# Own terms of two neighbour rounds made elsewhere in a graph network kernel

## What was changed

The own product of round one (16 to 32 features) becomes a ninth and tenth step of the node blocks in phase two: TensorE makes it, ScalarE keeps it with the bias in `own_fm`. In round one VectorE adds it to the neighbour product (`join`) before ScalarE's relu. The next round's own term comes out of the same product as the rows for the neighbours, with W2_l and W2_r side by side (`s_w2`, 32 columns); VectorE adds it to x1 at once. The blocks have 4, 4, 4, 4, 3, 3, 3 tiles in place of 4, 4, 4, 4, 4, 2, 3.

```diff
-TILES_OF = [4, 4, 4, 4, 4, 2, 3]
+TILES_OF = [4, 4, 4, 4, 3, 3, 3]
-READY = [17, 33, 50, 66, 83, 91, NCH - 1]
-START = [0, 15, 31, 47, 64, 80, 89]
+READY = [17, 33, 50, 66, 79, 91, NCH - 1]
+START = [0, 15, 31, 47, 64, 76, 89]
-STEPS = (6, 9)
+STEPS = (6, 10)
...
+        own_fm = agg[0:D_SAGE, 0, :]
...
# ScalarE, node_step
+                if j == 9:
+                    act.wait_ge(sg["own"], b + 1)
+                    nc.scalar.activation(own_fm[:, block_cols(b)], ps_node[0:D_SAGE, 0:w], ACT.Identity,
+                                         bias=s_b1[:, :]).then_inc(sg["held"], 1)
# ScalarE
             def relu(k, b):
-                w = TILES_OF[b] * P
-                act.wait_ge(sg["pre"], k + 1)
-                nc.scalar.activation(h_fm[:, block_cols(b)], ps_pre[k % 2][0:D_SAGE, 0:w], ACT.Relu,
-                                     bias=s_b1[:, :]).then_inc(sg["h"], 1)
+                act.wait_ge(sg["joined"], k + 1)
+                nc.scalar.activation(h_fm[:, block_cols(b)], h_fm[:, block_cols(b)], ACT.Relu,
+                                     bias=zero[0:D_SAGE, :]).then_inc(sg["h"], 1)
# TensorE, node_step
-                        pe.wait_ge(nb["x1f"], b)
+                        pe.wait_ge(sg["held"], b)
...
+                if j == 8:
+                    pe.wait_ge(nb["x1f"], b + 1)
+                    mm(ps_node[0:D_SAGE, 0:w], s_w1r[:, :], x1_fm[:, cols], start=True, stop=True).then_inc(sg["own"], 1)
# TensorE, sage_first
-                pe.wait_ge(nb["x1f"], NB)
-                wait(pe, sg["h"], k - 1)
+                wait(pe, sg["joined"], k - 1)
                 pe.wait_ge(sg["aggd"], k + 1)
-                mm(y, s_w1r[:, :], x1_fm[:, block_cols(b)], start=True, stop=False)
-                mm(y, s_w1l[:, :], aggd[k % 2][:, 0:w], start=False, stop=True).then_inc(sg["pre"], 1)
+                mm(ps_pre[k % 2][0:D_SAGE, 0:w], s_w1l[:, :], aggd[k % 2][:, 0:w],
+                   start=True, stop=True).then_inc(sg["pre"], 1)
# TensorE, sage_second
-                    last = mm(ps_y[k % 2][:, j * D_NODE:(j + 1) * D_NODE], h_fm[:, at:at + P], s_w2l[:, :],
+                    last = mm(ps_y[k % 2][:, 2 * j * D_NODE:2 * (j + 1) * D_NODE], h_fm[:, at:at + P], s_w2[:, :],
                               start=True, stop=True)
# TensorE, own_rows
-                for t in range(NT):
-                    mm(ps_y[0][:, t * D_NODE:(t + 1) * D_NODE], h_fm[:, t * P:(t + 1) * P], s_w2r[:, :],
-                       start=False, stop=False)
# VectorE
+            def join(k, b):
+                cols = block_cols(b)
+                dve.wait_ge(sg["held"], b + 1)
+                dve.wait_ge(sg["pre"], k + 1)
+                v.tensor_tensor(h_fm[:, cols], ps_pre[k % 2][0:D_SAGE, 0:TILES_OF[b] * P], own_fm[:, cols],
+                                ALU.add).then_inc(sg["joined"], 1)
...
             def keep_t2(k, b):
-                v.tensor_copy(t2_em[:, lo:lo + n, :], ps_y[k % 2][:, 0:n * D_NODE]
-                              .rearrange("p (j d) -> p j d", d=D_NODE)).then_inc(sg["x1"], 1)
+                v.tensor_copy(t2_em[:, rows, :], both[:, :, 0, :])
+                v.tensor_tensor(x1_em[:, rows, :], x1_em[:, rows, :], both[:, :, 1, :], ALU.add).then_inc(sg["x1"], 1)
# VectorE, first_pass, between the means of step n and keep_t2 of step n - 2
+                    for k in ranks_at(0, n - 1):
+                        join(k, RANK[0][k])
```

More of the change, by code:

```diff
@@ L68 @@
           [("s_w1l", SROWS, D_SAGE), ("s_w1r", D_NODE, D_SAGE), ("eyes", SROWS, D_NODE)] +
-          [(n, D_SAGE, D_NODE) for n in ("s_w2l", "s_w2r")] +
+          [("s_w2", D_SAGE, 2 * D_NODE)] +
           [(n, 1, D_NODE) for n in ("dec_b1", "s_b2")] +
@@ L146, in build @@
         eyes = W["eyes"]
-        s_w1l, s_w1r, s_b1, s_w2l, s_w2r, s_b2 = (W[n] for n in ("s_w1l", "s_w1r", "s_b1", "s_w2l", "s_w2r", "s_b2"))
+        s_w1l, s_w1r, s_b1, s_w2, s_b2 = (W[n] for n in ("s_w1l", "s_w1r", "s_b1", "s_w2", "s_b2"))
         w1_bd_all = sb("w1_bd", [P, 3, P])
@@ L300, in build @@
                         "dec own x1 x1t x1f rows inverted")
-        sg = sems("sg", "in0 in1 in2 weighed even odd zeroed aggd pre h tab x1 rows stored parts own out_ready")
+        sg = sems("sg", "in0 in1 in2 weighed even odd zeroed aggd pre h tab x1 rows stored parts own held joined out_ready")
         s_final = sem("s_final")
@@ L1219, in sage_first @@
                 w = TILES_OF[b] * P
-                y = ps_pre[k % 2][0:D_SAGE, 0:w]
-                pe.wait_ge(nb["x1f"], NB)
-                wait(pe, sg["h"], k - 1)
+                wait(pe, sg["joined"], k - 1)
                 pe.wait_ge(sg["aggd"], k + 1)
-                mm(y, s_w1r[:, :], x1_fm[:, block_cols(b)], start=True, stop=False)
-                mm(y, s_w1l[:, :], aggd[k % 2][:, 0:w], start=False, stop=True).then_inc(sg["pre"], 1)
+                mm(ps_pre[k % 2][0:D_SAGE, 0:w], s_w1l[:, :], aggd[k % 2][:, 0:w],
+                   start=True, stop=True).then_inc(sg["pre"], 1)
             def sage_second(k, b):
@@ L1797, in place_windows @@
                     dve.wait_ge(sg[done], windows_before(n + 1, p, side))
+            def join(k, b):
[4 more added lines that the diff above has]
+                                ALU.add).then_inc(sg["joined"], 1)
             def keep_t2(k, b):
-                n, lo = TILES_OF[b], FIRST_TILE[b]
+                rows = slice(FIRST_TILE[b], FIRST_TILE[b] + TILES_OF[b])
+                both = ps_y[k % 2][:, 0:2 * TILES_OF[b] * D_NODE].rearrange("p (j s d) -> p j s d", s=2, d=D_NODE)
                 dve.wait_ge(sg["tab"], k + 1)
-                v.tensor_copy(t2_em[:, lo:lo + n, :], ps_y[k % 2][:, 0:n * D_NODE]
-                              .rearrange("p (j d) -> p j d", d=D_NODE)).then_inc(sg["x1"], 1)
+                v.tensor_copy(t2_em[:, rows, :], both[:, :, 0, :])
+                v.tensor_tensor(x1_em[:, rows, :], x1_em[:, rows, :], both[:, :, 1, :], ALU.add).then_inc(sg["x1"], 1)
             def first_pass():
@@ L1833, in sage_round @@
                         mean_in(k, k)
+                        join(k, k)
                     if k:
@@ L1941, in pack @@
              "eyes": sides(np.eye(D_NODE, dtype=np.float32)), "s_w1r": w["W1_r"], "s_b1": w["sage_b1"],
-             "s_w2l": w["W2_l"], "s_w2r": w["W2_r"], "s_b2": w["sage_b2"],
+             "s_w2": np.concatenate([w["W2_l"], w["W2_r"]], axis=1), "s_b2": w["sage_b2"],
              "gam_stack": np.concatenate([w["edge_enc_g"], w["edge_blk_g"][0]]),
```

## The program it belongs to

```python
def _sage_conv(x, edge_index, W_l, b, W_r, num_nodes):
    src, dst = (edge_index[0], edge_index[1])
    msg_sum = jax.ops.segment_sum(x[src], dst, num_segments=num_nodes)
    deg = jax.ops.segment_sum(jnp.ones((edge_index.shape[1],), x.dtype), dst, num_segments=num_nodes)
    agg = msg_sum / jnp.maximum(deg, 1.0)[:, None]
    return agg @ W_l + b + x @ W_r

x = _layernorm(x + _L0_gnn_ref(x, edge_attr_8, src, dst, ...), axis=-1)     # 16 features, called x1 below
h = jax.nn.relu(_sage_conv(x, edge_index, W1_l, b1, W1_r, n))                # 16 -> 32
out = _sage_conv(h, edge_index, W2_l, b2, W2_r, n)                          # 32 -> 16
x = _layernorm(x + out, axis=-1)
```

## The kernel as it stood

| | |
|---|---|
| median of 3 runs | 2322.93 us (2314.66 to 2324.0) |
| the profiled execution, its time / its span | 2313.9 / 2312.0 us |
| TensorE busy | 1949.1 us (84%) |
| VectorE busy | 1558.8 us (67%) |
| ScalarE busy | 698.4 us (30%) |
| GpSimd busy | 1554.7 us (67%) |
| mean granted TensorE clock | 0.884 of full speed |

### One profiled run, no edit

The page is one execution under the profiler, slowest core; times in us unless marked ns, Lnnn a source line. Parts: engine busy times, 40 slices in busy tenths (PEclk is TensorE's granted clock), DMA queues, the critical chain, the costliest instruction groups (busy, mean ns, idle before and its releaser), DMA issues. The chain is left out here.

```text
span 2312.0 us, 45226 instructions
## 1 busy us (share of the span) xinstructions
PE 1949.1 (84%) x13462; PEld 1227.7 (53%) x13462; DVE 1558.8 (67%) x6118; ACT 698.4 (30%) x1218; POOL 1554.7 (67%) x1624
## 2 busy tenths in 40 slices
PE   8698899999998998998478787887888788787696
PEld 5465566565565665666244444444444444444366
DVE  5576667676677676577477777777777777777532
ACT  2233333333333333332132232333232233233210
POOL 1677777777777777775477777777777777777100
PEclk9999999999999999999577888788797787788687
DMA  2333333333333333332243444344343433333455
GB/s 62 86 90 79 85 87 89 78 91 86 81 89 84 86 91 78 84 93 64 68 110 99 103 107 101 101 108 105 101 103 103 103 102 103 99 88 80 171 215 217
DMA packets 217677, 229.26 MB, mean 99 GB/s; under 512 B 127597, under 2 KB 138990, under 8 KB 216002
## 3 DMA queue, kind: packets, MB, share of 16 engines
q1 hardware_dynamic: 162226, 171.67, 23.0%
q0 software_dynamic: 51584, 52.93, 12.8%
q10 hardware_dynamic: 3616, 1.69, 0.3%
HBM read 173.71 MB, written 52.41 MB: 98 GB/s over the span
## 5 line engine op out<-in xcount | busy, mean ns | idle before, releaser
L626 POOL DMA_INDIRECT arena<-send_tab,idx_ring x812 | 777.2, 957 | 347.4 <-issue 249.6
L626 POOL DMA_INDIRECT more_slots<-send_tab,idx_ring x800 | 764.4, 956 | 246.9 <-issue 246.0
L813 ACT ACTIVATE arena<-ps_pre,packed 128x512 f32<-128x512 f32 x303 | 208.3, 687 | 899.4 <-PE ps_pre L1102 557.9
L1624 DVE TENSOR_REDUCE var_buf<-arena 128x8 f32<-128x520 f32 x303 | 209.2, 692 | 277.4 <-ACT arena L818 276.8
L1123 PEld LDWEIGHTS ps_seg<-arena 128*64 128x64 f32 x4848 | 293.1, 148 | 188.3 <-issue 180.1
L1060 PE MATMUL ps_y<-w_bd,arena 128*128 128x128 f32 x2424 | 386.3, 307 | 0.0
L1060 PEld LDWEIGHTS ps_y<-w_bd,arena 128*128 128x128 f32 x2424 | 324.8, 208 | 76.8 <-issue 76.8
L1123 PE MATMUL ps_seg<-arena 128*64 128x38 f32 x4848 | 329.4, 240 | 3.9 <-DVE agg L1655 3.9
L1599 DVE TENSOR_SCALAR arena<-arena 128x500 bf16<-128x500 f16 x808 | 285.6, 358 | 33.1 <-PE ps_zt L1042 17.2
L818 ACT ACTIVATE arena<-ps_y 128x512 f32<-128x512 f32 x303 | 181.0, 597 | 413.5 <-PE ps_y L1060 408.9
L1102 PE MATMUL ps_pre<-arena,packed 128*128 128x512 f32 x404 | 268.6, 752 | 3.9 <-ACT arena L824 3.9
(11 more groups left out here) (224 smaller groups left out, 2312.5 us busy)
## 6 DMA issues: line engine op xcount, KB each, us to landing
arena<-rel_dram SPq DMA_DIRECT2D x202, 228.0 KB
arena<-pairs_dram SPq DMA_DIRECT2D x10, 3087.5 KB, 16.4
e_dram<-arena SPq DMA_DIRECT2D x101, 256.0 KB, 2.7
arena<-e_dram SPq DMA_DIRECT2D x101, 256.0 KB
pairs_dram<-arena SPq DMA_DIRECT2D x88, 237.5 KB
arena<-send_tab,idx_ring POOLq DMA_INDIRECT x812
more_slots<-send_tab,idx_ring POOLq DMA_INDIRECT x800
prw_ring<-recv_parts SPq DMA_DIRECT2D x404, 14.2 KB
```

The costliest lines, as they stand in the source:

```text
L626: nc.gpsimd.indirect_dma_start(out=g_deep[c % SLOTS][:, t, :], out_offset=None, in_=tab, in_offset=bass.IndirectOffsetOnAxis(ap=idx_ring[u ...
L813: nc.scalar.activation(h_buf[i], ps_pre[i][:, :], ACT.Silu, bias=bias).then_inc(h, 1)
L1624: v.tensor_reduce(out=var_buf[:, i * TILES:(i + 1) * TILES], in_=sq_buf[i][:, :, :], axis=AX.X, op=ALU.add).then_inc(done, 1)
```

## Measured

The kernel now needs 0.5% less time.

The changed kernel took 2304.95 us (median of 4, 2303.13 to 2308.93) beside 2320.42 us of the kernel before (median of 4); the ratio is 0.995, with a 95% interval of 0.9927 to 0.9973. It is faster, by less than one per cent. The two figures, 15 and 6 us, lie on either side of the 9 us that the traces show in the tail, by which is meant all that comes after the last edge sums.

A forecast was written before the change was run, and what follows sets the result against it. The prediction took the end to be a queue of loads, started late because own products held back groups that free buffers. From 2323 us, minus 8 in the tail, plus 3 in phase two, it forecast 2318 us, range 2309 to 2328.

The forecast's parts named there:

- The tail gains about 8 us: Last 140 us: four loads without a gap end 9 us earlier, round two starts within 1 us of before.
- The last two blocks' own products push back the weighing by 3.2 us: Before round one: own products delay the last block's first product 1.5 us and first group 1.7 us, 3.2 us.
- Six products moved into phase two cost 3 us: Phase two: six own products of about 1 to 1.5 us join a TensorE busy nearly 80%; 3 us lost.
- The sum, 2323 - 8 + 3 = 2318: Whole kernel: base 2323 us, less 8 us in the tail, plus 3 us in phase two, gives 2318 us.
- The strongest way to a slower kernel: Phase two and tail: moved products paid in full (9 us), loads gain only 3 us: 2329 us; chance of slower 0.10.

The follow-up runs named there:

- the second half alone: The kernel before with only round two changed: next rows and own term in one product, VectorE adding the latter; round one and blocks as before; 2314.75 us.

## Looking back

### Why the prediction missed the size

The main cause of the measured gain: the kernel's end is set by a queue of four loads of pair counts, and the 8.1 us of own products in round two (the product of each node's own features with their weights) stood in TensorE's order ahead of the groups whose ends free the buffers for two of them. In the kernel before the DMA engines stood still from 2261 to 2267 us for that reason. With the own products merely moved behind those groups, none removed, that gap is gone and the kernel took 2312.2 us instead of 2318.2, and the changed kernel, run beside the same kernel before, 2312.3 instead of 2318.8.

- *The tail gains about 8 us: 9 us as the four loads close up, less about 1 us in round one.* Right in kind, and the total close by some luck. From the last edge sums to the end the profiled executions took 145.0 us before and 136.1 us after, 8.9 us less. The last load was forecast to land about 31 us after the first was issued; from the end of the first group (2255.0) to the start of the last (2288.2) it took 33.2 us instead of 40.4. So the loads gave 7.1 us of the 9, as the queue took 3.8 us beside its four times 7.35 us and not about 2. The other 1.9 us of round two came from products that ran at a higher granted clock, which the prediction did not foresee: the first group took 4.57 us instead of 5.71. With the last four loads cut to 7 of 13 chunks the changed kernel fell by another 11.8 us and TensorE's waits for loads from 8.9 to 1.2 us, so this queue still bounds it.
- *The last two blocks' own products push back the weighing by 3.2 us, and round one gives that back.* Right: 1.9 and 1.75 us in the trace, and from the last edge sums to round two 79.3 us before, 79.4 after. The move of round one's own terms brings nothing that the times show: with it (and the new block sizes) but without the other half the kernel took 2318.05 us against 2318.24.
- *Six products moved into phase two cost 3 us.* No run shows this cost, though a part of it may hide in the scatter. The kernel with block sizes alone took 2317.25 us, and with the own products in phase two added 2318.05 us; their intervals reach 4 to 5 us to either side, so these medians cannot tell 0.8 us from 3. From the request for the source indices that opens phase two to the last edge sums it took 1048.5 us before and 1047.7 after. The four traces of this case with moved products average 1047.6 us there and the four without 1047.0, all between 1045.1 and 1049.0: about 0.6 us in place of 3. TensorE was busy for 81% to 83% of the stretch from 1300 to 2100 us and idle for the rest. The prediction also counted one product twice: only five of the six ran before the last edge sums (5.6 us in all), and the sixth is the one already charged to the weighing.
- *The sum, 2323 - 8 + 3 = 2318.* The step that failed was its base, and with it the range, whose lower end of 2309 us the first four executions (2304.95 us) undercut. The base of 2322.93 us was the median of three executions; 35 of the same kernel gave 2318.24 us, from 2308.87 to 2326.96. With that base, without the 3 us and with the tail's gain as measured the sum is 2318.2 - 8.9 = 2309.3 us. The first four executions of the changed kernel (2304.95 us) lay 4 us below that and the twelve later ones (2312.33 us) 3 us above; all sixteen together have their median at 2311.1 us. So of the 13 us between 2318 and 2304.95 the base holds 4.7 us, the cost in phase two that no run shows at most 3, the gain of the tail 0.9, and the rest, 4 us or more, is scatter that twelve more executions did not repeat. The range was too narrow for executions that spread by 18 us.
- *The strongest way to a slower kernel: all moved products paid in full in phase two (9 us), and loads that close up by only 3 us.* Did not happen: phase two took about 0.6 us more by the averages of four traces each, and the loads closed up by 7.1 us.

What stays open: whether the remaining differences between medians (3.5 us for the second half alone, by which round two's own term comes out of another product, 6 to 6.5 us for own products later and for the whole, where the tails say 7.3 to 8.9) mean anything. The traces put the last edge sums anywhere from 2167.0 to 2173.7 us; that scatter is of the same size. Most of it is there before phase two begins: the request that opens it comes at 1118.5 us in the kernel before and as late as 1125.9 us in the other traces, and what the executions do differently up to there was not looked into. Open as well is why the first group of round two ran in 4.3 to 4.6 us in the four traces with round one's own terms moved, and in 5.4 to 5.7 us in the three others where it can be read by itself.

### What to carry to other kernels

Where a ring of buffers is refilled from DRAM at the end of a kernel, the work that frees a buffer belongs ahead of all work that frees none: here a reordering of one line, with all the work still done, brought 7.3 us in the tail, where the whole change brought 8.9 us. Look for the idle stretch between loads, not only for the engine's wait at the end of them; the wait (7.1 us before, 8.9 us after) did not shrink when the time did. And take the base of a forecast from more than three executions when they differ by 9 us.

### What the runs showed of the hardware

Loads of 3.16 MB (3087.5 KB) from DRAM landed every 7.35 us, 430 GB/s, on the only core at work. The Trainium skill, "DMA: Bandwidth & Descriptors", section "Where 436 GB/s comes from", gives 435 GB/s for the ports into SBUF and about 358 GB/s for each core on the HBM side, half of what the memory stack gives to its two cores, and says that for transfers between HBM and SBUF the HBM side binds. The trace, with one core at work, agrees with the first figure. It does not agree with the second: at 358 GB/s such a load would take 8.8 us, an estimate from the page's figure, and the measurement decides.

The 50 products of a group took 3.0 us at a granted clock of 1.00, 4.4 to 4.7 us at 0.62 to 0.66, and 5.7 us at 0.50, the last in the first group of round two of the kernel before. Busy time and clock of the changed kernel in four stretches (length, busy of PE, PEld, DVE, ACT, POOL, clock, DMA share, GB/s), one in each of the last four groups:

```profile
2266.20:2269.10 2.90, 2.90 (x50) 2.62 (x50) 0.47 (x1) 0.00 (x0) 0.00 (x0) 1.00 1.01 434
2273.60:2278.10 4.50, 4.50 (x50) 3.83 (x50) 0.00 (x0) 0.00 (x0) 0.00 (x0) 0.62 1.02 437
2281.00:2285.50 4.50, 4.50 (x50) 4.12 (x49) 0.00 (x0) 0.00 (x0) 0.00 (x0) 0.63 1.01 434
2288.30:2292.50 4.20, 4.20 (x50) 3.79 (x49) 0.00 (x0) 0.00 (x0) 0.00 (x0) 0.66 0.02 4
```

That first group of the kernel before, in the same columns:

```profile
2246.30:2252.00 5.70, 5.70 (x51) 4.57 (x51) 0.00 (x0) 0.00 (x0) 0.00 (x0) 0.50 0.00 0
```

1.00 is the upper of the two levels, 2.4 GHz, and 0.50 the lower, 1.2 GHz; a mean of 0.62 to 0.66 is a stretch spent partly at 1.2 GHz. TensorE had waited for a load ahead of each of the four groups: 1.61, 2.92, 2.70 and 1.62 us. The first and the last waited equally long and ran at 1.00 and 0.66, so the wait just ahead does not settle the clock by itself; what does was not tried. In the kernel with the first half of the change alone (round one's own terms moved, new block sizes) the last group waited 0.80 us, ran at 1.00 and took 3.00 us. Such a difference, 1.4 to 1.7 us in the very last group, is as large as several terms of the sum.
